# First attention of a four-layer kernel: the two halves' preparation reordered, the masked keys written in two pieces, the head values moved behind the first scores

**Profile.** One profiled execution on the slowest core, in us unless ns is written; L12 is line 12 of the kernel. 1 busy time (PEld: TensorE's weight loads), 2 busy tenths in 40 slices (PEclk: granted clock), 3 DMA queues, 4 the chain that ended last, 5 costly groups with the idle time before them and its releaser, 6 DMA issues.

```text
span 434.0 us, 6263 instructions; the slowest of 8 cores (425.1 to 434.0 us)
## 1 busy us (share of the span) xinstructions
PE 350.5 (81%) x1897; PEld 270.6 (62%) x1897; DVE 306.5 (71%) x1253; ACT 198.2 (46%) x465; POOL 176.5 (41%) x186
## 2 busy tenths in 40 slices
PE   6779999589999976697999976475637897698585
PEld 3559867367777743594689855263425686467455
DVE  5794663638888876945959239999998979437662
ACT  2355496267777632443524432333222676157032
POOL 4144313177888821531405000778648571000121
PEclk9999999989999998998999995558567999979988
DMA  7900104953445440000252000200000000000000
GB/s 204 307 9 2 25 4 116 215 142 104 147 136 143 133 121 0 2 2 2 91 201 70 31 0 1 60 1 0 1 1 2 2 2 1 0 2 0 2 0 13
DMA packets 14521, 24.86 MB, mean 57 GB/s; under 512 B 1278, under 2 KB 5782, under 8 KB 14231
## 3 DMA queue, kind: packets, MB, share of 16 engines
q1 hardware_dynamic: 14467, 24.46, 19.6%
q10 hardware_dynamic: 20, 0.01, 0.0%
HBM read 23.35 MB, written 1.11 MB: 56 GB/s over the span
## 4 chain that ended last, share of the span: by engine, by line
PE 54%; DVE 28%; ACT 5%; DMA 4%; POOL 4%; issue 3%; SPq 1%; DVEq 0%; POOLq 0%
PE scores L860 9%; DVE selection L1704 8%; PE turned L879 7%; PE result L731 5%; DVE m8b L1697 4%; PE scores L684 4%; PE scores L1076 3%; PE scores L910 3%; PE turned L874 3%; PE turned L704 2%; DVE probabilities L1720 2%; DMA expert_ring<-in_experts 2%; PE result L974 2%; DVE mx L1718 2%; DVE m8a L1697 2%
## 5 line engine op out<-in xcount | busy, mean ns | idle before, releaser
L2265 POOL TENSOR_TENSOR w_low<-expert_ring,w_high 128x512 fp32r<-128x512 f32 (+1 forms) x32 | 40.6, 1285 | 45.3 <-ACT w_high L1283 39.7
L1395 ACT ACTIVATE big<-scores,small_weights 128x512 f32<-128x512 f32 x64 | 41.8, 682 | 22.7 <-PE scores L860 22.7
L2190 POOL TENSOR_TENSOR rstd<-ve,minus_half 128x2 f32<-128x2 f32 (+1 forms) x16 | 10.9, 679 | 97.5 <-DVE ve L1628 96.8
L1704 DVE MATCH_REPLACE8 selection<-m8b,selection 128x77 f32<-128x77 f32 x192 | 40.2, 222 | 0.0
L684 PE MATMUL scores<-keys_X_X,queries 128*128 128x308 f32 x64 | 26.5, 551 | 15.6 <-ACT probabilities L1333 14.3
L704 PE MATMUL turned<-ident,probabilities 128*128 128x128 f32 (+2 forms) x130 | 23.0, 303 | 19.5 <-POOL probabilities L2232 8.8
L2250 POOL TENSOR_TENSOR probabilities<-probabilities,rs 128x616 f32<-128x616 f32 (+1 forms) x20 | 22.1, 1112 | 38.5 <-DVE rs L1733 38.5
L1320 ACT ACTIVATE big<-turned 128x384 f32<-128x384 f32 (+2 forms) x40 | 20.2, 512 | 36.3 <-PE turned L704 36.3
L731 PE MATMUL result<-values_X_X,big 128*128 128x128 f32 x260 | 36.0, 290 | 0.7 <-ACT big L1320 0.7
L860 PE MATMUL scores<-x_high,w_high 128*128 128x512 f32 x64 | 31.8, 496 | 5.7 <-POOL w_low L2265 5.7
L731 PEld LDWEIGHTS result<-values_X_X,big 128*128 128x128 f32 x260 | 34.3, 206 | 2.3 <-ACT big L1320 1.5
(11 more groups left out here) (288 smaller groups left out, 916.8 us busy)
## 6 DMA issues: line engine op xcount, KB each, us to landing
expert_ring<-in_experts SPq DMA_DIRECT2D x48, 256.0 KB, 4.6
productsF<-gates_by_row SPq DMA_DIRECT2D x16, 256.0 KB, 4.2
head_weights<-in_heads SPq DMA_DIRECT2D x1, 2048.0 KB, 13.8
head_weights<-in_heads3F SPq DMA_DIRECT2D x1, 2048.0 KB, 9.5
small_weights<-in_small SPq DMA_DIRECT2D x1, 832.0 KB, 7.7
values_by_rows<-values_X_X SPq DMA_DIRECT2D x1, 616.0 KB
values_X_X<-values_by_rows SPq DMA_DIRECT2D x1, 576.0 KB
values_by_rows<-values_X_X SPq DMA_DIRECT2D x1, 308.0 KB
```

The source lines that it names most:

```text
L1395: nc.scalar.activation(big[:, s, (slot_ + f) * SEQ:(slot_ + f + 1) * SEQ], sc[:, s, f % 2, :], ACT.Gelu, bias=bias1(e, f)).then_inc(*a.tic ...
L1704: nc.vector.match_replace(work, m8[:, s, h, :], src, TAKEN).then_inc(*v.tick())
L2265: nc.gpsimd.tensor_tensor(low[:, n % 2, cols], raw(n, part)[:, cols], exact(high[:, n % 2, cols]), ALU.subtract)\
```

**Starting point.**

| | before |
|---|---|
| time, median of 3 (lowest, highest) | 437.08 us (434.68, 441.66) |
| profiled execution: its time, its span | 435.79 us, 434.0 us (slowest core) |
| spans of the eight cores | 425.1 to 434.0 us |
| granted TensorE clock, mean | 0.91 of full speed |
| busy: PE, DVE, ACT, POOL | 81%, 71%, 46%, 41% |
| first maximum of the scores on DVE starts at | 14.37 us |
| second maximum of the scores on DVE starts at | 17.64 us |

**Task.**

```python
def _L0_xattn_ref(query, key_in, value, Wq, bq, Wk, bk, Wv, bv, Wo, bo):   # HEAD = 16, D = 128, DK = 8
    def proj(x, W, b):
        return (x @ W.T + b).reshape(B, -1, HEAD, DK).transpose(0, 2, 1, 3)
    q, k, v = proj(query, Wq, bq), proj(key_in, Wk, bk), proj(value, Wv, bv)
    attn = softmax(einsum('bhqd,bhkd->bhqk', q, k) / sqrt(DK), axis=-1)
    x = einsum('bhqk,bhkd->bhqd', attn, v).transpose(0, 2, 1, 3).reshape(B, S, HEAD * DK)
    return x @ Wo.T + bo
x = x + _L0_xattn_ref(_layernorm(x), ctx_1024, ctx_1024, ...)              # x (4, 512, 128), ctx (4, 77, 128)
```

**Modification.** The weights of the first steps become small and the offset of thread 1 falls from 2.5 to 1.7. From the first unit on the merged order stays as it was; ahead of it, it becomes (n0 to n2 normalisation, q queries, u0 the first unit; the number behind the colon is the thread): n0:0, n1:0, n2:0, n0:1, q:0, n1:1, u0:0, n2:1, q:1, u0:1. Before it was n0:0, n0:1, n1:0, n1:1, n2:0, n2:1, q:0, q:1, u0:0, u0:1. The normalised rows are written by VectorE in n1; TensorE transposes them and ScalarE copies them out in n2; ScalarE's exponential of the first unit is in u0. The keys are masked in two instructions of eight heads, and each of the first two units of scores waits for its own. The masked values are made by GpSimd only after thread 1's rows are normalised, and the values by rows move from unit 0 of thread 0 to its unit 1, on TensorE and ScalarE. ScalarE loads the table of Exp, and computes the tanh, ahead of the keys' and values' copies.

```diff
-LAG = 2.5
+LAG = 1.7
     if st == "X0" and s == 0:
-        return [LIGHT] * 3 + [WEIGHT[st]] * (steps_of(st) - 4) + [1.0]
+        return [0.6] * 4 + [WEIGHT[st]] * (steps_of(st) - 5) + [1.0]
+    if st == "X0":
+        return [0.6] * 2 + [1.0] * 2 + [WEIGHT[st]] * (steps_of(st) - 4)
...
# TensorE
-                        pe.wait_ge(*(after("keys ready", st) if st in HEADROWS else after("keys ready", st, g)))
+                        if st != "X0":
+                            pe.wait_ge(*(after("keys ready", st) if st in HEADROWS else after("keys ready", st, g)))
...
                             claim(s, b, st, u)
+                            if st == "X0" and u < 2:
+                                pe.wait_ge(*after("keys ready", st, hf))
...
-                        if st == "X0" and s == k == 0:
+                        if st == "X0" and s == 0 and k == 1:
                             head_row_values(st, 1)
...
# ScalarE
-                        if st == "X0" and s == k == 0:
+                        if st == "X0" and s == 0 and k == 1:
                             head_row_values(st, 1)
...
+                act.wait_ge(*after("ones"))
+                load_table(ACT.Exp)
                 act.wait_ge(early_in, 16)
+                nc.scalar.activation(tg[:, :], vec("gate"), ACT.Tanh).then_inc(*a.tick("tanh"))
                 head_rows("X0", 1)
-                nc.scalar.activation(tg[:, :], vec("gate"), ACT.Tanh).then_inc(*a.tick("tanh"))
...
# VectorE
-                        nc.vector.tensor_tensor(K["X0"][:, :].rearrange("p (h k) -> p h k", h=H16),
-                                                ctxk[:, :].unsqueeze(1).to_broadcast([P, H16, KEYS]),
-                                                headmask[:, :].unsqueeze(2).to_broadcast([P, H16, KEYS]), ALU.mult)\
-                            .then_inc(*v.tick("keys ready", "X0"))
+                        for n in range(2):
+                            heads = slice(n * H8, (n + 1) * H8)
+                            nc.vector.tensor_tensor(K["X0"][:, n * UNIT:(n + 1) * UNIT].rearrange("p (h k) -> p h k", h=H8),
+                                                    ctxk[:, :].unsqueeze(1).to_broadcast([P, H8, KEYS]),
+                                                    headmask[:, heads].unsqueeze(2).to_broadcast([P, H8, KEYS]), ALU.mult)\
+                                .then_inc(*v.tick("keys ready", "X0", n))
...
# GpSimd
-                    if st == "X0" and s == 0:
-                        pool.wait_ge(*after("ctx values out", st))
-                        masked(head_values, ctxv, "head values", st)
...
+                        if st == "X0" and s == k == 0:
+
+                            pool.wait_ge(*after("xn", 1, st))
+                            pool.wait_ge(*after("ctx values out", st))
+                            masked(head_values, ctxv, "head values", st)
```

**Forecast.** VectorE was taken to set attention's pace once the second unit's scores arrive. The second maximum moving from 17.64 to 18.0 us gave +0.4 us, within about 1 us, so 437.2 us was forecast, range 434.0 to 440.5.

**After the run.** The kernel now needs 0.85% more time.

The changed kernel is slower by somewhat under 1%, although its median is the lower one: 438.7 us over 20 runs (435.33 to 456.18) against 442.62 us (432.87 to 445.33) for the kernel before. Both kernels have executions in which the cores of a die had a lower mean granted clock, and more of the long times fell to the kernel before; with those executions left out the ratio to the kernel before is 1.0085, 95% interval 1.0058 to 1.0111, about 3.7 us. The profiled execution took 437.41 us with a span of 435.7 us, against 435.79 and 434.0.

What follows compares the result with a forecast made beforehand.

Steps and rivals of the forecast that it cites:

- what sets the pace: Attention: once the second unit's scores are there, VectorE works almost without a gap until TensorE takes over at about 30 us.
- the new wait: ScalarE's first exponential stands ahead of the other half's copy, putting the second maximum at 18.0 us against 17.64.
- the early table load: Kernel start: loading ScalarE's table earlier buys nothing, as TensorE's fillers run from 7.15 us for 2.34 us anyway.
- the early rows: Own half's start: its transposed copy comes at 9.95 us, so queries can start at about 10.3 us.
- the sum of +0.4 us: Second maximum: the gain turns into a new wait, 18.0 us against 17.64, within about 1 us either way.
- TensorE at its usual rate: First attention: queries to first maximum take 2.5 us, as in the kernel before; the other half's likewise 2.5 us.
- an unlikely way to 441 us: TensorE's granted clock falls from 10 to 18 us; with the delay and later values by rows, the end moves 4 us.
- The values by rows: Moved later, they fall into TensorE's slack beside VectorE's work, with hardly any room, and may add some tenths.
- The first maximum: First unit of the own half: its maximum starts near 12.8 us instead of 14.37.

**Why the prediction named the cause and missed the size.**

**The main cause.** The change is slower because the merged order puts the exponential of the own half's first unit ahead of the copy of the other half's transposed rows in ScalarE's stream. The other half's queries and scores can't start until VectorE has finished the first unit and ScalarE its exponential, and from the first to the second maximum it takes 5.67 us in the mean instead of 3.26. With the copy alone put ahead of the exponential again, the distance was 1.55 us and the expert part started at 52.42 us instead of 55.37, ahead of the 53.48 of the kernel before; the mean span of the cores went from 430.1 to 427.3 us. The wait by itself only eats what the early first unit gains. What makes the change a loss is what comes with it: TensorE, which waits in this order, runs part of the stage at its lower rate, and the late values by rows cost a little.

**Right: what sets the pace, and the new wait.** It was said that VectorE works without a gap once the second unit's scores are there, so that the change is worth what it moves the second maximum, and that the first unit's gain turns into a wait behind the first exponential. The sum for that distance was 0.8 + 0.8 + 0.71 + 0.38 + 2.5 = 5.2 us; with TensorE kept at work by dummy matmuls (fillers) in its waits it measured 5.31 us on all eight cores. VectorE was not quite without a gap: behind the late values by rows it waited 0.3 us ahead of the fourth maximum.

**Right: the early table load and the early rows buy little.** On core 5 the own half's rows were ready at 5.6 us (4.97 + 0.60), and their transposition still ran behind the fillers, at 8.46 us.

**Wrong in size: the sum of +0.4 us, within 1 us.** The starts, as means of the cores, lose 1.9 us by the start of the expert part: the first maximum comes 1.27 us earlier, the second is 2.41 us further behind it, and 0.50 and 0.25 us are added up to the fourth maximum and from there to the expert part. The steps that were mis-sized:

- *TensorE at its usual rate.* The sum took the durations from the kernel before, whose TensorE was nearly always at work there, and kept the loss of the clock as an unlikely way to 441 us. The lower rate came in part on seven of the eight cores. In the changed order TensorE works in short bursts. On core 5 the own half's queries took 1.22 us instead of 0.70 and the first scores 2.42 instead of 1.30: it was still at the rate of its first fillers. On five other cores the granted clock fell later, on two to 0.50 (1.2 GHz) from 18 to 21 us. With fillers in the waits the granted clock stayed at 1.00 on every core from 8 to 28 us, and the expert part started 1.3 us earlier in the mean, 1.0 us if only the cores with slow first fillers are compared (five with the added fillers, seven without). The second maximum then came at 17.40 us, where the kernel before had 17.38. The Trainium skill says in "TensorE: Matmul & The Clock Gate", section "What's actually happening", that a monitor of TensorE's recent activity gates its clock between 1.2 and 2.4 GHz. The fall behind a stretch with 1.99 us of work in 4, and its absence with fillers, agree with that; one core kept its full grant behind the same 1.99 us.
- *The values by rows, put at "some tenths".* They cost 0.4 us: from the second to the fourth maximum it took 5.3 us in all variants that had them late and a full clock, against 4.9 in the kernel before and again 4.9 with them put back. With the lower clock it was 5.4 in the mean.
- *The first maximum,* forecast 1.6 us earlier, came 1.27 us earlier in the mean. It differed from core to core, from 10.54 to 13.92 us, where the kernel before had 13.95 to 14.37.

The slowest core of the profiles, core 5, loses 2.2 us up to the expert part. It is not the later fall of the clock that parts the cores: with fillers no core fell between 8 and 28 us, and they still started the expert part between 52.05 and 54.85 us. In the changed order the own half's first steps stand alone at the head of the chain, so the start depends on the rate of the first five fillers, 1.24 us on one core and 2.34 on seven. The slowest core, which is the metric, is one of the seven. The measured ratio, 1.0085, says 2.5 to 4.8 us; the rest of it has not been located, since behind this point core 5's remaining time was the same within 0.5 us in the two profiles (380.3 and 379.8 us).

**The step that failed.** It is the sum, and in it the durations of TensorE's matmuls, taken at their usual rate. The prediction found a loss of 0.4 us and let it vanish in "within about 1 us either way", so that its forecast, 437.2 us, was that of no change, although the two terms beside it, the waiting TensorE and the late values by rows, could only add to the loss. The lower rate came to 1.0 to 1.3 us of the stage and the values by rows to 0.4. The time lies inside the range of 434.0 to 440.5 us, but the kernel is measurably slower where practically no change was forecast. That the lower rate also costs this much by the end is not shown: with the fillers the mean span was 431.1 us against 430.1, with standard errors of 0.5 and 0.3.

**Half of the change was good.** With the whole order put back and the rest kept, the expert part started at 51.80 us instead of 53.48 and the mean span was 426.9 us against 428.6 before, with standard errors of 0.6 and 0.5. With nothing between the first two scores any more, the distance of the first two maxima went from 3.26 to 1.55 us, for the 0.4 us that the late values by rows cost later.

**What to carry to other kernels.**

When steps of two threads are merged into in-order streams, check on every engine what a step moved ahead now stands in front of: an early first unit is worth nothing if its last step (here an exponential of 0.72 us that waits for another engine) stands ahead of a short copy that the other thread needs. Work out the start of the second unit, not of the first. And durations read from a stretch where TensorE was always busy need not hold in an order that leaves it waiting: price them at the lower rate too, and look at all cores, since they do not change rate together.

**What the runs showed of the hardware.**

- GpSimd's masking of the values and VectorE's work beside it held each other up. In the kernel before it was the normalised rows on six cores (2.62 us instead of 0.60 on core 5) and the masking of the keys on core 1 (3.50 instead of 1.43). On core 2 the router's 128x16 operation took 2.15 us instead of 0.16, and GpSimd's own row grew to 3.64. With the masking moved behind the rows and the old order, it was the router's operation again (2.27 us on core 5), while GpSimd's own row grew from 2.26 to 3.50 us beside VectorE's masking of the keys. The Trainium skill's "GPSIMD Engine Reference", section "1. Specifications", lists GpSimd's SBUF interfaces as shared with VectorE, with contention for VectorE instructions in a 2-port mode or with two SBUF inputs. The rows of the keys' masking and of the router's operation, which have two SBUF inputs, agree; in which mode the normalised rows were written no run shows. In the old order the later masking did not remove the wait, it moved it to an operation that nothing near it waited for; in the changed order GpSimd's 2.26 us fell where VectorE had nothing to do.
- The cores change TensorE's rate at different moments in the same program. In the changed kernel, on core 1 the first scores took 1.30 us and the later group of eight matmuls 3.87; on core 5 it was 2.42 and 2.34. Core 1 had come up by its first scores and fell back in its wait, core 5 came up only after its first scores. The windows of core 5 showed a full grant all the same, so there the rows' durations told what the granted clock did not.
